# A Mamba mixer and a mixture of experts on eight cores: step matrix with B's columns, one-column z operations, later high parts and plain matrices, mean subtracted by TensorE

## The chip, the cores and the metric

The program runs on the 8 cores of one Trainium2 chip, two dies of four cores. Each core works alone; no data passes between them. A time is the device time of the slowest core in microseconds, the median over runs. The profile is of one execution; TensorE is PE in it, VectorE DVE, ScalarE ACT, GpSimd POOL, SyncE SP.

## The reference

```python
def _ssm_forward(hidden_states, z, ...):              # z = layernorm(x); hidden_states = ctx_1024
    x = einsum('ed,bld->bel', in_proj_w, hidden_states)
    u = silu(depthwise causal conv of 4 taps (x) + conv_b)          # 256 channels, 256 positions
    x_dbl = einsum('ke,bel->bkl', x_proj_w, u)        # 8 rows dt_lo, 16 rows B, 16 rows C
    delta = softplus(einsum('er,brl->bel', dt_proj_w, dt_lo) + dt_proj_b)
    # 16 states for each channel, over the positions:
    state = state * exp(delta * -exp(A_log)) + (delta * u) * B
    y = sum over states (state * C) + D * u
    return y * silu(z)

x = x + ssm(ctx_1024, layernorm(x))
h = layernorm(x)
# shared expert and 8 routed experts, each down(silu(gate(h)) * up(h)), H 256, I 512;
# top 2 of softmax(h @ wg.T), their weights normed to 1
x = x + experts(h)
```

The batch is 4, the sequence 256, H 256. `L0_xattn_conv_b` and `L0_xattn_D` are drawn anew.

## The kernel before, in words

A core owns one half of the positions of one batch row (128 positions, `OWN`); the core of the second half works over a window of 256 positions (`WIN`), so every core computes the window. Channels are two halves of 128 (`KH`), k = 0, 1. Everything is written out by hand: each engine has its own list of instructions, and semaphores tie them.

*Front.* SyncE issues the parameters, then x in two layouts, the two whole matrices of the shared expert, and raw matrix 0. TensorE runs eight fillers (`keep_warm`, matmuls on constants whose result nobody reads, L310 and L313), the input projection (L318), the product of the two low-rank matrices that makes `step_map` (L322; ScalarE copies it, L570) and the bias (L328). VectorE runs the conv taps (L782), two fillers following each; ScalarE makes the tanh of the conv (L573), VectorE u from it (L787). Then TensorE adds `step_map`ᵀu into the step sizes (L344, halves in the order (0,0), (1,0), (0,1), then B by matmuls of its own, L357, then (1,1)), the C rows (L362) and transposes u (L338). ScalarE takes the absolute value, exp, 1 + e and ln of the step size (L582 to L594); VectorE combines them to delta (L801, L807, L813) and delta times u (L819), writes B, transposed, into `b_t` (L795, L796) and the C rows (L860). SyncE sends the C rows to memory and fetches them back, spread over all partitions (`c_all`), in four groups. Eight fillers stand between the turning of u and that of delta (L366 to L369).

*Scans.* GpSimd multiplies the identity by B (`diag_b`, L721). Eight units: two channel halves times four groups of four states. For each, TensorE makes the drives (L391, eight matmul records), ScalarE the decays (L611, four exponentials), VectorE scans (L828; the first unit in two halves, L852), GpSimd multiplies by C (`parts`, L738; the last by VectorE, L837) and TensorE adds the states by transposes (L407). Drives have two buffers: drives(u+2) waits for scan u. Decays and states have three. The z operations are the norm of x: statistics on VectorE (L791, L868), negated mean and half variance (L873, L874, between the halves of the first scan, two columns each), log and exponential on ScalarE (L552, L557), a Newton step and the shifts on GpSimd (L705 to L716), tanh and z on ScalarE (L636, L639), their product on GpSimd (L745).

*Weights.* 27 matrices of 512 KB are used in the order of `ORDER`: gate and up of an expert, down two steps later. The two of the shared expert are used whole in fp32. The down matrices of steps 1, 3, 5 and 7 are plain: used as they are, loaded over `diag_b` once the last drive is made (L294). The other 21 (`SPLITS`) come into a ring of eight; ScalarE converts each to a high part (`split_hi`, L549) and GpSimd subtracts to a low part (`split_lo`, L729), and each product is hi·hi, lo·hi and hi·lo. SyncE issues the matrices in the order of use, and waits in its queue where it must: for the last drive ahead of a plain one, for a low part ahead of a raw one that reuses a buffer (L299). `HI_IN_UNIT` says after which units' decays ScalarE converts a part: 0, 2 and 6. Behind the scans it loads a table and converts until eight are done (L646 to L649); in the expert steps it converts up to three a step, to the count of `highs_by` (L679).

*Behind the scans.* y times the gate with its row sum (L844), the mean (L890), the subtraction (L894), statistics (L898, L900), x1 itself (L905). TensorE transposes the centred halves (L446), ScalarE copies them (L652), splits them (L657), loads the tanh table and enters the loop of nine expert steps: tanh (L666), the exponential of the routing (L670), the high part of the transposed hidden state (L677). VectorE does the routing and the gated and hidden products (L928 to L978). TensorE does gate and up of step 0 (L459), the logits (L451), gate and up (L479), the turn of the hidden state (L493), down (L522, plain ones L501). VectorE adds x1 (L983), SyncE stores.

## Time and profile before

| | us |
|---|---|
| median of 2 runs | 99.98 (98.53 and 101.42) |
| the profiled execution | 99.43 |
| its span, slowest core | 97.6 (cores 90.8 to 97.6) |
| PE, POOL, ACT, DVE busy | 86.9, 70.4, 60.0, 51.8 |

Spans run from the first to the last instruction of a core; the profiled execution's own time has what lies around it too.

### The profile page before, as it was taken

To read this page: it belongs to the slowest core of one execution; us is meant where nothing else is said; L and a number is where in the kernel's file an instruction comes from. 1 tells how busy PE (TensorE), PEld (TensorE's weight loads), DVE (VectorE), ACT (ScalarE), POOL (GpSimd) and SP (SyncE) were. 2 spreads that over 40 slices of the span, in tenths; PEclk is the share of its full clock that TensorE was granted. 3 is DMA by queue.
4 is the path that set the end of the run, shared out by engine and by line. 5 is a ranking of instruction groups with operands and counts; after the bars stand their busy time and mean duration, and the time that the engine had idled before them with its cause. 6 is when DMAs were issued, how large, how long until landed. Compare 5 with 4: busy or idle time off the path is not lost.

```text
span 97.6 us, 1324 instructions; the slowest of 8 cores (90.8 to 97.6 us)
## 1 busy us (share of the span) xinstructions
PE 86.9 (89%) x433; PEld 66.8 (68%) x433; DVE 51.8 (53%) x94; ACT 60.0 (61%) x107; POOL 70.4 (72%) x60
## 2 busy tenths in 40 slices
PE   4999999929994799997299999999999999999990
PEld 1376967617873689842143788988898888888970
DVE  1039365999547949976550599344415340525121
ACT  5047894990399990999682099986697571404300
POOL 2030179965860709999999999999999999997000
PEclk9999999996699759999966999999999999999999
DMA  1898800599999200019998999669999100000001
GB/s 22 173 213 267 290 16 23 93 144 367 337 307 346 112 0 0 0 17 339 371 260 243 331 309 304 200 198 299 341 290 342 44 0 0 0 0 0 0 0 54
DMA packets 5366, 16.23 MB, mean 166 GB/s; under 512 B 600, under 2 KB 1256, under 8 KB 5360
## 3 DMA queue, kind: packets, MB, share of 16 engines
q1 hardware_dynamic: 5360, 16.16, 54.7%
q8 instruction: 3, 0.05, 0.2%
q14 instruction: 3, 0.02, 0.1%
HBM read 16.02 MB, written 0.14 MB: 165 GB/s over the span
## 4 chain that ended last, share of the span: by engine, by line
PE 80%; DMA 6%; issue 5%; DVE 4%; ACT 2%; SPq 0%; DVEq 0%; ACTq 0%
PE drives L391 15%; PE drives L479 12%; PE bank L479 11%; PE drives L310 8%; PE drives L522 7%; PE drives L501 7%; DMA w_raw<-weights 6%; PE bank L493 4%; PE drives L459 3%; PE bank L459 3%; PE bank L407 2%; PE bank L344 2%; PE drives L318 1%; PE drives L322 1%; ACT w_hi L549 1%
## 5 line engine op out<-in xcount | busy, mean ns | idle before, releaser
L729 POOL TENSOR_TENSOR w_lo<-w_raw,w_hi 128x1024 fp32r<-128x1024 f32 (+1 forms) x22 | 49.5, 2292 | 0.0
L549 ACT CAST w_hi<-w_raw 128x1024 fp32r<-128x1024 f32 x21 | 21.7, 1054 | 4.9 <-DMA w_raw<-weights 4.9
L391 PE MATMUL drives<-diag_b,du_t 128*128 128x256 f32 x64 | 18.1, 441 | 2.5 <-issue 2.5
L828 DVE TENSOR_TENSOR_SCAN state<-decay,drives 128x1024 f32<-128x1024 f32 x7 | 15.9, 2279 | 5.0 <-PE drives L391 2.8
L391 PEld LDWEIGHTS drives<-diag_b,du_t 128*128 128x128 f32 x64 | 13.7, 221 | 5.2 <-issue 3.1
L962 DVE SCALAR_TENSOR_TENSOR decay<-decay,drives 128x512 f32<-128x512 f32 x9 | 6.2, 686 | 16.8 <-ACT decay L666 16.7
L738 POOL TENSOR_TENSOR part<-state,c_all 128x512 f32<-128x512 f32 x7 | 8.9, 1270 | 8.1 <-DVE state L828 3.9
L611 ACT ACTIVATE decay<-bank,a_neg 128x255 f32<-128x255 f32 x32 | 12.2, 498 | 1.4 <-PE bank L376 1.4
L666 ACT ACTIVATE decay<-drives,half_scale 128x512 f32<-128x512 f32 x9 | 6.2, 692 | 10.2 <-PE drives L479 9.3
L310 PE MATMUL drives<-filler 128*128 128x512 bf16 (+1 forms) x39 | 10.7, 414 | 1.7 <-DVE filler L776 1.4
L721 POOL TENSOR_TENSOR diag_b<-par,b_t 128x512 f32<-128x512 f32 (+1 forms) x10 | 8.3, 868 | 1.2 <-DVE b_t L796 1.2
L310 PEld LDWEIGHTS drives<-filler 128*128 128x128 bf16 x39 | 3.8, 106 | 5.8 <-issue 1.7
L501 PE MATMUL drives<-diag_b,hid_hi 128*128 128x256 f32 x32 | 7.6, 379 | 0.0
L970 DVE SCALAR_TENSOR_TENSOR state<-decay,wts,bank 128x512 f32<-128x512 f32 x9 | 6.7, 748 | 0.4
L561 ACT ACT_TABLE_LOAD x5 | 6.4, 1283 | 0.8 <-PEq L1031 0.7
L501 PEld LDWEIGHTS drives<-diag_b,hid_hi 128*128 128x128 f32 x32 | 5.8, 190 | 0.6
L479 PE MATMUL drives<-w_hi,xc_hi 128*128 128x512 f32 x16 | 5.8, 441 | 0.0
L407 PEld LDWEIGHTS bank<-par,part 128*128 128x128 f32 x32 | 4.2, 151 | 2.0 <-DVE part L837 0.9
L493 PE MATMUL bank<-par,state 128*128 128x128 f32 x36 | 5.4, 272 | 0.0
L407 PE MATMUL bank<-par,part 128*128 128x128 f32 x32 | 5.0, 288 | 0.4 <-DVE part L837 0.4
L782 DVE SCALAR_TENSOR_TENSOR conv<-drives,par,conv 128x256 f32<-128x256 f32 x6 | 2.6, 478 | 5.1 <-ACT conv L567 5.0
L493 PEld LDWEIGHTS bank<-par,state 128*128 128x128 f32 x36 | 4.4, 140 | 1.1
(135 smaller groups left out, 132.8 us busy)
## 6 DMA issues: line engine op xcount, KB each, us to landing
w_raw<-weights SPq DMA_DIRECT2D x21, 512.0 KB, 7.1
diag_b<-weights SPq DMA_DIRECT2D x4, 512.0 KB, 6.7
w_whole<-weights SPq DMA_DIRECT2D x2, 512.0 KB, 8.0
c_all<-c_wire SPq DMA_DIRECT2D x4, 256.0 KB, 7.8
par<-params SPq DMA_DIRECT2D x1, 262.5 KB, 3.1
xz_sb<-xz SPq DMA_DIRECT2D x1, 256.0 KB, 6.1
xo_sb<-xo SPq DMA_DIRECT2D x1, 128.0 KB, 4.5
out<-result SPq DMA_DIRECT2D x1, 128.0 KB, 1.7
```

What stands on the lines that cost most here:

```text
L310: nc.tensor.matmul(bank_of[:, 0:cols], filler[:, 0:P], filler[:, 0:cols], start=True, stop=True)
L391: mm = nc.tensor.matmul(to[:, :, b, :], du_t[:, k, b, :], diag_b[:, b, first:first + some, :], start=(b == 0), stop=True, skip_group_check ...
L407: mm = nc.tensor.matmul(ps_y[k][:, 0:P], part[u % 2][:, n, :], ident, start=False, stop=(g == GROUPS - 1 and n == NG - 1), is_transpose=Tr ...
L479: mm = nc.tensor.matmul(out_bank, x[:, k, :], w[s][:, k * I:(k + 1) * I], start=(t == 0), stop=(t == len(todo) - 1))
L493: mm = nc.tensor.transpose(ps_hid[i % 2][:, c * P:(c + 1) * P], hid[i % 2][:, c * P:(c + 1) * P], ident)
L501: mm = nc.tensor.matmul(ps_out, hid_hi[i % 2][:, c, :].bitcast(F32), w_down[PLAIN_DOWNS.index(i)][:, c * H:(c + 1) * H], start=False, stop ...
L549: nc.scalar.copy(w_hi[j % SPLIT][:, :], w_raw[j % RAW][:, :]).then_inc(w_hi_done, 1)
L611: ins = nc.scalar.activation(decay[u % RING][:, n, 1:], ps_delta[k][:, 1:WIN], ACT.Exp, scale=a_neg[:, c:c + 1])
L721: ins = nc.gpsimd.tensor_tensor(diag_b[:, b, first:first + some, :], ident.unsqueeze(1).to_broadcast([P, some, P]), b_t[:, b, first:first ...
L729: return nc.gpsimd.tensor_tensor(w_lo[j % SPLIT][:, nc_cols], w_raw[j % RAW][:, nc_cols], w_hi[j % SPLIT][:, nc_cols].bitcast(F32), ALU.su ...
L738: nc.gpsimd.tensor_tensor(part[u % 2][:, :, :], state[u % RING][:, :, OWN:], c_all[:, g * NG:(g + 1) * NG, :], ALU.mult).then_inc(part_don ...
L828: nc.vector.tensor_tensor_scan(state[u % RING][:, :, :].rearrange("p n t -> p (n t)"), decay[u % RING][:, :, :].rearrange("p n t -> p (n t ...
```

## The change

SyncE fetches the four plain matrices three places later. ScalarE's conversions within the units go from units 0, 2 and 6 to units 3 and 6, and behind the scans it converts to five parts in all, not eight; the loop of the expert steps takes the others. Its table load moves from unit 2 to unit 3, the exponential of A ahead of the tanh of the conv. `step_map` is laid out by channel half with 16 columns of B's weights behind the first half's, so that the first half's step matmuls give B too (144 columns), and B's own matmuls go; VectorE reads B after ScalarE has read the step size (same bank). The first half's two step matmuls come together, then the C rows, then the second half's. The C rows are copied ahead of the first step sum. Ten fillers and not eight at the start, three and not twelve between the taps, none ahead of the turn of delta. The negated mean and half variance of z are made one column at a time, four operations ahead of the first scan. z comes first and tanh of z is one operation on both halves. At the end x1 is made and transposed, and the negated mean, spread over 128 columns, is added by a matmul with the identity; the statistics are those of x1. Removed tensors and semaphores are left out below.

```diff
@@ -63,9 +63,11 @@
+SENT_LATE = 3
...
+FETCH = sorted(range(MATS), key=lambda n: n + (SENT_LATE - 0.5 if n in PLAIN else 0))
@@ -78,7 +80,8 @@
-HI_IN_UNIT = [1, 0, 1, 0, 0, 0, 1, 0]
+HI_IN_UNIT = [0, 0, 0, 1, 0, 0, 1, 0]
+HI_FIRST = 5
@@ -141,7 +143,7 @@
-        step_map = sb("step_map", [P, KH, H])
+        step_map = sb("step_map", [P, KH, KH, P + NS])
@@ -211,10 +210,11 @@
-        ps_step = [bank[at][:, 0:BLOCKS * P].rearrange("p (b c) -> p b c", b=BLOCKS) for at in (4, 7)]
+        ps_step_b = bank[4][:, 0:BLOCKS * (P + NS)].rearrange("p (b c) -> p b c", b=BLOCKS)
+        ps_bt = ps_step_b[:, :, P:]
+        ps_step = [ps_step_b[:, :, 0:P], bank[7][:, 0:BLOCKS * P].rearrange("p (b c) -> p b c", b=BLOCKS)]
...
-        ps_bt = bank[6][:, H:H + BLOCKS * NS]
@@ -279,8 +279,9 @@ SyncE
-            for n, (i, m) in enumerate(ORDER):
-                if n == FIRST_MATS:
+            for at, n in enumerate(FETCH):
+                i, m = ORDER[n]
+                if at == FIRST_MATS:
@@ -310,7 +311,7 @@ TensorE
-            keep_warm(8)
+            keep_warm(10)
@@ -327,9 +328,9 @@
-            for k, j in TAP_ORDER:
-                pe.wait_ge(taps_done[k], j)
-                keep_warm(2, cols=3 * P)
+            for k in range(KH):
+                pe.wait_ge(taps_done[k], DC - 1)
+                keep_warm(2 - k, cols=3 * P)
@@ -340,33 +341,26 @@
+                cols = P + NS if k == 0 else P
                 for b in range(BLOCKS):
-                    mm = nc.tensor.matmul(ps_step[k][:, b, :], u2[:, half, b * P:(b + 1) * P], step_map[:, half, k * P:(k + 1) * P],
-                                          start=False, stop=(half == KH - 1), skip_group_check=True)
+                    mm = nc.tensor.matmul((ps_step[1] if k else ps_step_b)[:, b, :], u2[:, half, b * P:(b + 1) * P],
+                                          step_map[:, half, k, 0:cols], start=False, stop=(half == KH - 1), skip_group_check=True)
...
+            pe.wait_ge(b_cols_done, 1)
             pe.wait_ge(u_done, 1)
             add_step(0, 0)
-            add_step(1, 0)
             pe.wait_ge(u_done, KH)
             add_step(0, 1).then_inc(dtp_done, 1)
             pe.wait_ge(par2_in, 16)
-            for b in range(BLOCKS):
-                for k in range(KH):
-                    mm = nc.tensor.matmul(ps_bt[:, b * NS:(b + 1) * NS], u2[:, k, b * P:(b + 1) * P], xp_w[:, k, NS:],
-                                          start=(b == 0 and k == 0), stop=(k == KH - 1), skip_group_check=True)
-            mm.then_inc(bt_done, 1)
-            add_step(1, 1).then_inc(dtp_done, 1)
             for k in range(KH):
                 mm = nc.tensor.matmul(ps_xdbl[0:NS, 0:OWN], xp_w[:, k, 0:NS], u2[:, k, OWN:], start=(k == 0), stop=(k == KH - 1))
             mm.then_inc(xdbl_done, 1)
+            add_step(1, 0)
+            add_step(1, 1).then_inc(dtp_done, 1)
             turn_u(0)
             turn_u(1)
-            keep_warm(2)
-            for step in (exp_done, q_done, t_done):
-                pe.wait_ge(step, 1)
-                keep_warm(2)
@@ -436,14 +430,25 @@
+            def turn_x1(k):
+
+                pe.wait_ge(x1_done, k + 1)
+                nc.tensor.matmul(ps_xct[k][:, 0:P], x1[:, k * P:(k + 1) * P], ident, start=True, stop=False, is_transpose=True,
+                                 skip_group_check=True)
+
+            def centre(k):
+
+                pe.wait_ge(mean_done, 1)
+                nc.tensor.matmul(ps_xct[k][:, 0:P], mean_down[:, :].to_broadcast([P, P]), ident, start=False, stop=True,
+                                 skip_group_check=True).then_inc(xct_done, 1)
+
+            turn_x1(0)
             keep_warm(1)
             pe.wait_ge(gated_y_done, KH)
-            keep_warm(2)
-            for k in range(KH):
-                pe.wait_ge(xc_done, k + 1)
-                nc.tensor.transpose(ps_xct[k][:, 0:P], xc[:, k * P:(k + 1) * P], ident).then_inc(xct_done, 1)
+            keep_warm(1)
+            centre(0)
+            turn_x1(1)
+            centre(1)
@@ -567,7 +572,9 @@ ScalarE
-            nc.scalar.mul(step_map[:, :, :], ps_map, 0.5).then_inc(map_done, 1)
+            nc.scalar.mul(step_map[:, :, :, 0:P], ps_map.rearrange("p h (k c) -> p h k c", k=KH), 0.5).then_inc(map_done, 1)
+            act.wait_ge(par2_in, 16)
+            nc.scalar.activation(a_neg[:, :], a_log, ACT.Exp).then_inc(a_exp_done, 1)
...
             tables("natural_log_exp_and_others")
-            act.wait_ge(par2_in, 16)
-            nc.scalar.activation(a_neg[:, :], a_log, ACT.Exp).then_inc(a_exp_done, 1)
@@ -627,24 +632,23 @@
-                if u == 2:
+                if u == GROUPS - 1:
                     tables("exp_and_others")
                 if u == GROUPS:
-                    act.wait_ge(shift_done, 2)
+                    act.wait_ge(shift_done, 1)
...
                     for half in range(KH):
-                        nc.scalar.activation(tanh_z[:, half, :], xz_sb[:, half, 0:OWN], ACT.Tanh, bias=shift[:, half:half + 1],
-                                             scale=half_root[:, half:half + 1]).then_inc(tanh_z_done, 1)
-                    for half in range(KH):
-                        nc.scalar.activation(z[:, half, :], xz_sb[:, half, 0:OWN], ACT.Identity, bias=whole_shift[:, half:half + 1],
+                        nc.scalar.activation(z[:, half, :], xz_sb[:, half, 0:OWN], ACT.Identity, bias=shift[:, half:half + 1],
                                              scale=root[:, half:half + 1]).then_inc(z_done, 1)
+                    act.wait_ge(z_done, KH)
+                    nc.scalar.activation(tanh_z[:, :, :], z[:, :, :], ACT.Tanh, scale=0.5).then_inc(tanh_z_done, 1)
...
             tables("natural_log_exp_and_others")
-            while split < SPLIT:
+            while split < HI_FIRST:
@@ -688,7 +692,7 @@ GpSimd
-            nc.gpsimd.tensor_scalar(live_half[:, :], live, 0.5, None, ALU.mult).then_inc(live_done, 1)
+            nc.gpsimd.tensor_scalar(step_map[:, :, 0, P:], xp_w[:, :, NS:], 0.5, None, ALU.mult).then_inc(b_cols_done, 1)
@@ -710,10 +714,7 @@
-                nc.gpsimd.tensor_scalar(half_root[:, :], r, 0.5, None, ALU.mult).then_inc(zn_link, 1)
-                pool.wait_ge(zn_link, 4)
-                nc.gpsimd.tensor_tensor(shift[:, :], neg_mean[:, :], half_root[:, :], ALU.mult).then_inc(shift_done, 1)
-                nc.gpsimd.tensor_tensor(whole_shift[:, :], neg_mean[:, :], r, ALU.mult).then_inc(shift_done, 1)
+                nc.gpsimd.tensor_tensor(shift[:, :], neg_mean[:, :], r, ALU.mult).then_inc(shift_done, 1)
@@ -790,10 +791,11 @@ VectorE
-            dve.wait_ge(bt_done, 1)
-            dve.wait_ge(live_done, 1)
-            nc.vector.tensor_scalar(b_t[:, 0, :], ps_bt[:, 0:NS], live_half[:, :], None, ALU.mult)
-            nc.vector.tensor_scalar(b_t[:, 1, :], ps_bt[:, NS:], 0.5, None, ALU.mult).then_inc(b_t_done, 1)
+            dve.wait_ge(abs_done, 1)
+            nc.vector.tensor_scalar(b_t[:, 0, :], ps_bt[:, 0, :], live, None, ALU.mult)
+            nc.vector.tensor_copy(b_t[:, 1, :], ps_bt[:, 1, :]).then_inc(b_t_done, 1)
+            dve.wait_ge(xdbl_done, 1)
+            nc.vector.tensor_scalar(c_rows[:, :], ps_xdbl[0:NS, 0:OWN], 0.5, None, ALU.mult).then_inc(c_rows_done, 1)
@@ -856,8 +858,6 @@
             step_sum(0)
-            dve.wait_ge(xdbl_done, 1)
-            nc.vector.tensor_scalar(c_rows[:, :], ps_xdbl[0:NS, 0:OWN], 0.5, None, ALU.mult).then_inc(c_rows_done, 1)
@@ -867,11 +867,13 @@
             ins.then_inc(zmv_done, 1)
+            dve.wait_ge(zmv_done, 1)
+            for k in range(KH):
+                nc.vector.tensor_scalar(neg_mean[:, k:k + 1], mv[:, k, 0:1], -1.0, None, ALU.mult)
+                ins = nc.vector.tensor_scalar(neg_half_v[:, k:k + 1], mv[:, k, 1:2], EPS, -0.5, ALU.add, ALU.mult)
+            ins.then_inc(vneg_done, 1)
             dve.wait_ge(zeros_set, 1)
             first_scan(0)
-            dve.wait_ge(zmv_done, 1)
-            nc.vector.tensor_scalar(neg_mean[:, :], mv[:, 0:KH, 0], -1.0, None, ALU.mult)
-            nc.vector.tensor_scalar(neg_half_v[:, 0:KH], mv[:, 0:KH, 1], EPS, -0.5, ALU.add, ALU.mult).then_inc(vneg_done, 1)
             step_total(1)
@@ -884,26 +886,30 @@
             last_parts()
+            def x1_half(k):
+
+                at = slice(k * P, (k + 1) * P)
+                dve.wait_ge(gated_y_done, k + 1)
+                nc.vector.tensor_tensor(x1[:, at], ps_y[k][:, 0:P], xo_sb[:, at], ALU.add).then_inc(x1_done, 1)
+
+            def x1_stats(k):
+
+                dve.wait_ge(x1_done, k + 1)
+                nc.vector.bn_stats(stats[:, KH + k, :], x1[:, k * P:(k + 1) * P]).then_inc(x1_stats_done, 1)

+            x1_half(0)
+            x1_stats(0)
             gated_y(1)
...
-            nc.vector.tensor_scalar(mean[:, :], y_sum[:, 1:2], sum0[:, :], 1.0 / H, ALU.add, ALU.mult).then_inc(mean_done, 1)
-            dve.wait_ge(mean_done, 1)
-            for k in range(KH):
-                at = slice(k * P, (k + 1) * P)
-                nc.vector.scalar_tensor_tensor(out=xc[:, at], in0=ps_y[k][:, 0:P], scalar=mean[:, :], in1=xo_sb[:, at],
-                                               op0=ALU.subtract, op1=ALU.add).then_inc(xc_done, 1)
-            for k in range(KH):
-                dve.wait_ge(xc_done, k + 1)
-                nc.vector.bn_stats(stats[:, KH + k, :], xc[:, k * P:(k + 1) * P]).then_inc(xc_stats_done, 1)
+            nc.vector.tensor_scalar(mean_down[:, :], y_sum[:, 1:2], sum0[:, :], -1.0 / H, ALU.add, ALU.mult).then_inc(mean_done, 1)
+            x1_half(1)
+            x1_stats(1)
...
-            for k in range(KH):
-                at = slice(k * P, (k + 1) * P)
-                ins = nc.vector.tensor_tensor(x1[:, at], ps_y[k][:, 0:P], xo_sb[:, at], ALU.add)
-            ins.then_inc(x1_done, 1)
```

## Rows read from the trace of the kernel before

**Rows 1.** Span and mean granted clock of two cores.

```profile
core 4: 95.8 us, clock 0.962
...
core 7: 97.6 us, clock 0.947
```

**Rows 2.** The page's strip of the granted clock, core 7, 40 slices, tenths.

```profile
PEclk9999999996699759999966999999999999999999
```

**Rows 3.** The chain that ended last, core 7: start, length (us), what.

```profile
16.41 0.48 ACT decay L611
...
18.14 0.93 DVE neg_mean L873
19.07 1.00 DVE neg_half_v L874
...
22.15 5.38 PE drives L391 x16
...
28.01 1.97 PE drives L391 x8
...
41.39 6.11 DMA w_raw<-weights
...
48.88 2.86 PE drives L459 x4
```

**Rows 4.** Waits of 12 to 47 us, core 7: total, times, longest (us).

```profile
DVE state L828 <- PE drives L391: 2.8, 2, 1.4
```

**Rows 5.** Timeline of VectorE, core 7: start, length, operation, [idle before, releaser].

```profile
20.84 1.21 DVE L852 TENSOR_TENSOR_SCAN state<-decay,drives 128x512 f32<-128x512 f32 x1
...
29.96 4.46 DVE L828 TENSOR_TENSOR_SCAN state<-decay,drives 128x1024 f32<-128x1024 f32 x2 [2.06 <-ACT decay L611]
...
41.08 2.29 DVE L828 TENSOR_TENSOR_SCAN state<-decay,drives 128x1024 f32<-128x1024 f32 x1
...
45.70 0.21 DVE L890 TENSOR_SCALAR mean<-y_sum,sum 128x1 f32<-128x1 f32 x1
```

**Rows 6.** Timeline of ScalarE, core 7, 7 to 52 us.

```profile
9.59 1.28 ACT L561 ACT_TABLE_LOAD   x1
...
11.54 0.39 ACT L582 ACTIVATE step_abs<-bank 128x256 f32<-128x256 f32 x1 [0.42 <-PE bank L344]
...
25.90 1.05 ACT L549 CAST w_hi<-w_raw 128x1024 fp32r<-128x1024 f32 x1 [4.01 <-DMA w_raw<-weights]
...
42.72 3.89 ACT L549 CAST w_hi<-w_raw 128x1024 fp32r<-128x1024 f32 x4
```

**Rows 7.** The chain that ended last on core 4.

```profile
16.98 0.47 ACT decay L611
...
48.69 1.96 PE drives L459 x4
```

**Rows 8.** Timeline of TensorE, core 7: the fillers.

```profile
1.44 3.59 PE L310 MATMUL drives<-filler 128*128 128x512 bf16 x8 [1.44 <-DVE filler L776]
...
8.04 2.12 PE L310 MATMUL drives<-filler 128*128 128x384 bf16 x12
...
13.81 1.89 PE L310 MATMUL drives<-filler 128*128 128x512 bf16 x8
```

**Rows 9.** Busy time in one stretch of core 7: length, VectorE busy (instructions), clock, DMA.

```profile
12.34:20.84 8.50, 6.76 (x17) 1.00 0.35 56
```

**Rows 10.** Timeline of core 1, 48.8 to 54.5 us.

```profile
48.89 0.16 ACT L670 ACTIVATE drives<-drives 128x8 f32<-128x8 f32 x1 [1.81 <-DVE drives L929]
...
49.87 0.69 ACT L666 ACTIVATE decay<-drives,half_scale 128x512 f32<-128x512 f32 x1 [0.82 <-PE drives L479]
...
53.03 0.75 DVE L970 SCALAR_TENSOR_TENSOR state<-decay,wts,bank 128x512 f32<-128x512 f32 x1
...
54.32 0.38 PE L493 MATMUL bank<-par,state 128*128 128x128 f32 x2
```

**Rows 11.** The page's costliest groups, core 7: busy, mean ns, idle time before.

```profile
L729 POOL TENSOR_TENSOR w_lo<-w_raw,w_hi 128x1024 fp32r<-128x1024 f32 (+1 forms) x22 | 49.5, 2292 | 0.0
```

20 lines of the change are left out of this document (8 added, 12 removed).

## The prediction

> **What bounds the kernel now.** I read the cores first. Core 7 is the slowest at 97.6 us with the lowest granted clock; core 4, 95.8 us, is the next that matters [rows 1]. The profiled execution took 99.43 us, so 1.83 us lie around the span of core 7; it is 0.55 us under the 99.98 us median of the two runs, and I sum against it. The strip of the granted clock shows three drops after the first rise, in slices 10 and 11, 14 and 15, and 21 and 22 [rows 2]: TensorE at 1.2 instead of 2.4 GHz, each behind a stretch in which it had waited.
>
> The chain that ended last [rows 3] goes through three stages. Up to about 21 us a dependent run through TensorE, ScalarE and VectorE makes the step sizes; in it stand two VectorE operations of two columns, 0.93 and 1.00 us. From 21 to 43 us eight scans run on VectorE, fed by TensorE (drives) and ScalarE (decays). Then the projections: TensorE without a gap to the end. In front of them stands no arithmetic: a weight transfer, issued at 41.39 us and landed 6.11 us later, its conversion, and only then the copy of the transposed input, so that the first projection starts at 48.88.
>
> The scans take 2.29 us each and should follow each other. They don't: VectorE waits twice for TensorE, 2.8 us in all [rows 4], because a unit of drives takes 2.69 us at the low clock (5.38 for two) against 1.97 at the high one [rows 3], and once 2.06 us for a decay [rows 5]. The decay was late because ScalarE, in order, sat 4.01 us on a high part whose weights had not landed, and then loaded a table, 1.28 us [rows 6].
>
> The projections end the same way on every undisturbed core: core 4 starts them at 48.69 [rows 7] and ends its span at 95.8, 47.1 us later.
>
> **The change part by part, times of core 7.**
>
> *Start.* Two more fillers ahead of the input projection. Eight take 3.59 us, 0.45 each, against 0.24 for the same eight at 13.81 [rows 8]; the clock rises about there. Bounds 0 (the parameters land late) and +0.9; I take +0.4, nearest to one filler at each level.
>
> *Step size.* The twelve fillers between the taps (2.12 us, until 10.16 [rows 8]) become three, so the first step matmuls need not queue behind them; the second half's are no longer in front of the first. That frees the step size about 0.5 us earlier, but ScalarE's table load ends at 10.87 [rows 6], 11.25 with the start's delay. The small exponential, 0.23 us, has moved ahead of it. So the absolute value starts at 11.25 and not 11.54: 0.3 gained. B's columns cost 16 more columns in four matmuls and take eight matmul records away; b_t comes at 11.7, 0.6 earlier, behind the absolute value (a new wait; behind it on VectorE stand the C rows, which gain all the same). The C rows leave for the wire 1.2 us earlier. No group waits on them now, so they are worth nothing.
>
> *Until the first scan's second half.* In 12.34 to 20.84 VectorE is busy 6.76 of 8.50 us [rows 9]. The z operations go from 1.93 us to four of one column. The rows have no such pair, but the mean, one column, takes 0.21 us [rows 5] beside a GpSimd without idle time [rows 11]. So 0.6 us, overlap counted (bounds 0.3 and 4.0, four times the 1.00 of the dearer two-column one). VectorE then has 5.4 us of work. The waits shrink too: eight fillers held the turn of delta until 15.70 (1.89 us from 13.81) [rows 8]; now it starts when delta is there, near 13.6, and the decays when ScalarE has done its last logarithm, 14.6 and not 16.03. VectorE becomes the limit: 11.7, plus 5.4, plus 0.8 of hand-overs gives 17.9 for the second half, against 20.84 [rows 5]. Gain 2.9 us.
>
> *Scans.* High part 1 moves from unit 2 to unit 6, part 0 from unit 0 to unit 3. Part 1's weights landed when ScalarE stopped waiting, at 25.9; at unit 6 ScalarE stands near 30. So the 4.01 us wait goes. The table load moves behind the decays of unit 3; the decays of unit 4 then end near 25.3, 0.3 ahead of need. Next late is the decay of unit 5, behind z and one tanh (0.92 and 0.45 us): 0.3 us. TensorE has no idle stretch like that ahead of 20.98, so I expect no drop and units of 1.8 to 1.97 us, below 2.29. From 17.9: second half 1.15, six scans of 2.27, wait 0.3, the gated product and its sum 0.6, gives the eighth scan at 33.6 and not 41.08. Of these 7.5 us, 2.9 are the front's.
>
> *Tail.* Behind the last scan (2.29, to 35.9) the parts, the transposes, the gated product and the mean stay: mean at 45.70 [rows 5] is 2.33 behind the scan's end. Half 0 of x1 is turned before; the mean is added by one fp32 matmul of 128 columns. This replaces subtraction then transpose. I get 3.36 us from the scan's end to the first projection: 39.3. Bounds 3.1 and 3.75 (the old order without ScalarE's wait). ScalarE has the table and three conversions left instead of five; four take 3.89 us [rows 6], so it is free at 37.6. The weights that it needs landed before 34. Those of part 7 are no longer behind a plain matrix that waits for the last drive. On core 7 that wait and the low clock behind it cost most: 48.88 becomes 39.3, 9.6 us, and the low clock, 2.86 for a pair that takes 1.96 [rows 3, 7], some 0.9 to 1.6 more (one or both of the first two).
>
> *Given back.* The conversions 5 to 7 land in step 0, behind the exponential of the routing at 48.89 on core 1 [rows 10], and ahead of the tanh of step 1 at 49.87. Three of 0.97 us push that tanh to 51.9: 2.0 us. Queued behind it on VectorE are the gated product, the rest of the routing and the hidden product, 53.03 to 53.78. TensorE needs this at 54.32. So 0.5 us are covered and TensorE stands 1.5 us. Bounds 0 and 2.5.
>
> *GpSimd.* Its 22 low parts are busy 49.5 us [rows 11]; two are halves of 1.28 us, so the twenty whole ones, which follow the last product by the states without a pause, take 47. They start near 34.4 and end at 81.4. Their last use is 1.5 us ahead of the last matmul, at 84 or 85; covered, with 3 us to spare. The later plain matrices pass SyncE's queue behind up to three raw ones and are used 10 us or more behind landing: nothing.
>
> *Sum.* Core 4 runs 0.57 us behind core 7 in front (16.98 against 16.41) [rows 3, 7] and becomes the slowest: 39.3 + 0.6 + 1.5 + 47.1 = 88.5, plus 1.8, is 90.3 us.
>
> **A rule against it.** The chain shows the two-column operations at 0.93 and 1.00 us [rows 3] and a one-column one takes 0.21 [rows 5], all beside a busy GpSimd. The Trainium skill, VectorE: DVE Perf Modes, "The TRN2 errata", says that SBUF operations pay a fixed latency per instruction, and its rules for authors ask to minimize the number of operations. By it four operations for two would double the price, which is the third rival's time, 93.7; by the one-column row it falls. I go with the row.
>
> **The rivals.**
> 1. *No stall in step 1*: the conversions fit into ScalarE's idle 0.82 us [rows 10] and the routing is done sooner. For it: ScalarE has gaps there. Against: three conversions are 2.9 us. 90.3 - 1.5 = 88.8. Chance 0.12.
> 2. *The clock drops once on the slowest core*, in the scans or at the new stall of 1.5 us. For: the drops now stand behind idle times of near 2 us. Against: 1.5 is shorter. A drop costs 1.4 (a wait for drives) to 1.7: 92.0. Chance 0.18. Two or three drops: 93.7 to 95.4, chance 0.07.
> 3. *One-column operations cost what two-column ones do*: 4.0 for 0.6 us, ahead of the first scan: 93.7. Chance 0.07. In this case the change doesn't do what it says at that place.
> 4. *Too few fillers*: seventeen are gone ahead of the drives. If TensorE's clock stays low over the whole scan stage, a unit costs 2.69 plus 0.85 for its transposes, 1.25 above the scan: six of them 7.5, so 97.8; with one more drop 99.4, no change (0.06). It goes on the other side if the low level reaches into the projections: each drop there costs 1.6, and from the third on the time is over 102, say 102.6 (0.05). For: the clock fell behind the wait ahead of 20.98. Against: that wait is what shrinks, and TensorE has work nearly all the time after it.
>
> **How the numbers follow.** Forecast 90.3 with chance 0.45, the rest as above. Faster by over 2%, below 98.0, are the forecast, rivals 1 to 3 and the drops: 0.89. Within 2%, about what a measurement of this kernel can tell from no change: 0.06. Slower: 0.05. The range reaches from the case without a stall and with a shorter start, 88.3, to three drops, 95.5.
>
> **What would show it.** Right: z operations of 0.2 us each and the first scan's second half near 17.9; no wait for weights on ScalarE among the scans; eighth scan near 33.6; first projection near 39.3 to 39.9; ScalarE idle ahead of the copy of the transposed input; a TensorE gap of 1.5 us at the turn of step 1; no drop in the strip between 6 us and the end. Wrong: a low clock at the drives, a scan that waits over 0.5 us, a projection that waits for a low part, or a front that gains under 2 us.

## The result: 0.921 of the time before

The changed kernel takes 91.12 us in the median of 11 runs, the kernel before 98.96 us in 10: ratio 0.9206, 95% interval 0.9170 to 0.9243. In the profiled execution (96.1 us) cores 0, 1, 6 and 7 were granted a clock of 0.81 from 45 us on, which no step of the change explains; the ratios leave such executions out, and I read the other four cores.

The cores of the changed kernel: span and mean granted clock.

```profile
core 2: 86.0 us, clock 1.000
core 3: 88.3 us, clock 0.981
core 4: 86.2 us, clock 1.000
core 5: 88.7 us, clock 0.981
```

These four come in two kinds, 2.3 to 2.5 us apart. With the 1.8 us around the span, 88.7 gives 90.5 us. Two windows of core 3 (length, then busy time and instructions of PE, PEld, DVE, ACT, POOL, granted clock, DMA share, GB/s) and rows of its TensorE show what sets the kinds apart.

```profile
4.00:9.90 5.90, 5.59 (x23) 3.43 (x21) 2.42 (x6) 2.41 (x7) 1.38 (x4) 1.00 0.93 251
9.90:13.40 3.50, 3.24 (x13) 2.48 (x13) 1.73 (x6) 2.33 (x6) 0.00 (x0) 0.51 0.42 140
```

```profile
5.68 1.46 PE L319 MATMUL drives<-par 128*128 128x259 f32 x4
...
9.25 0.50 PE L311 MATMUL drives<-filler 128*128 128x384 bf16 x2 [0.16 <-DVE conv L783]
10.16 0.50 PE L311 MATMUL drives<-filler 128*128 128x384 bf16 x1 [0.41 <-DVE conv L783]
10.59 2.26 PE L346 MATMUL bank<-step_map,u 128*128 128x144 f32 x8
...
51.08 0.66 PE L498 MATMUL bank<-par,state 128*128 128x128 f32 x4 [1.28 <-DVE state L976]
```

The input projection starts at 5.68 us on core 3 and the clock stands at its lower level from 9.9 to 13.4 us, just where the eight step matmuls run: 2.26 us. On core 2 the projection starts at 4.96, the clock stays full, and the same eight take 1.24 us:

```profile
9.44 1.24 PE L346 MATMUL bank<-step_map,u 128*128 128x144 f32 x8
```

There is a third kind. On cores 6 and 7 the low level lasts 6.8 us, until 16.1:

```profile
9.30:16.00 6.70, 6.32 (x26) 5.08 (x26) 3.73 (x12) 4.08 (x10) 2.65 (x5) 0.50 0.41 148
```

From 45 us on these two can't be compared. But in the profiles of four experiments below such a drop goes with a mean clock of 0.962, and a short one with 0.977 to 0.981. By this mark it sits in the timed executions of the changed kernel too: cores at 0.962 span 89.0 to 89.3 us there, and one of them (89.3) is the slowest in the execution of 91.12 us.

Before, no core dropped near 10 us. There all eight dropped first between 21.4 and 23.7 us. That drop is not behind the wait for weights: on core 7 it came at 22.5, and that wait ended at 25.90 [rows 6]. TensorE had waited just before, for delta times u:

```profile
20.98 0.44 PE L376 MATMUL bank<-par,delta_t 128*128 128x128 f32 x2 [1.60 <-DVE du_t L819]
```

Three cores dropped again near 33 us, behind the late decays, and two between 47 and 50 us [rows 2]. All of these are gone: from 16.1 us on no core drops to the lower level while it works.

VectorE on core 3, the rows that answer to [rows 5]:

```profile
16.96 0.15 DVE L872 TENSOR_SCALAR neg_mean<-mv 128x1 f32<-128x1 f32 x1
17.03 0.14 DVE L873 TENSOR_SCALAR neg_half_v<-mv 128x1 f32<-128x1 f32 x1
...
17.22 1.22 DVE L854 TENSOR_TENSOR_SCAN state<-decay,drives 128x512 f32<-128x512 f32 x1
...
19.20 1.21 DVE L854 TENSOR_TENSOR_SCAN state<-decay,drives 128x512 f32<-128x512 f32 x1
20.33 13.37 DVE L830 TENSOR_TENSOR_SCAN state<-decay,drives 128x1024 f32<-128x1024 f32 x6
...
34.23 2.29 DVE L830 TENSOR_TENSOR_SCAN state<-decay,drives 128x1024 f32<-128x1024 f32 x1
...
38.44 0.21 DVE L906 TENSOR_SCALAR mean_down<-y_sum,sum 128x1 f32<-128x1 f32 x1
```

The four operations on z take 0.26 us together, and seven and a half scans follow each other without one wait: 15.0 us from the first scan's second half to the eighth. The first projection starts at 39.64 us, 5.41 behind the eighth scan's start. ScalarE on the same core, beside [rows 6] and [rows 10]:

```profile
12.88 0.39 ACT L587 ACTIVATE step_abs<-bank 128x256 f32<-128x256 f32 x1 [1.02 <-PE bank L346]
...
35.87 2.94 ACT L554 CAST w_hi<-w_raw 128x1024 fp32r<-128x1024 f32 x3
39.23 0.60 ACT L656 COPY xc_t<-drives 128x128 f32<-128x128 f32 x2 [0.42 <-PE drives L442]
...
44.30 2.94 ACT L554 CAST w_hi<-w_raw 128x1024 fp32r<-128x1024 f32 x3
47.13 0.69 ACT L670 ACTIVATE decay<-drives,half_scale 128x512 f32<-128x512 f32 x1
```

It now waits 0.42 us for the centred input, where before the input waited for a conversion and its weights. The other three conversions stand ahead of the tanh of step 1, and TensorE waits 1.28 us at 51.08 for the hidden state, which it transposes there (the turn of step 1, L498). From the first projection to this turn it takes 11.44 us, where core 1 took 10.01 before, from this row to the turn at 54.32 [rows 10]: 1.43 us given back.

```profile
44.31 1.95 PE L459 MATMUL drives<-w_whole,xc_t 128*128 128x512 f32 x4 [0.91 <-ACT xc_t L652]
```

### The profile page after: what moved, and what is told of

Same layout as the page of the kernel before. It is cut to its first block, busy times and chain, and to the rows that moved or that the text cites. A ratio compares the mean times of both kernels' runs of the same rounds, so it can differ in the third digit from the quotient of the medians.

```text
span 94.3 us, 1280 instructions; the slowest of 8 cores (86.0 to 94.3 us)
## 1 busy us (share of the span) xinstructions
PE 88.1 (93%) x413; PEld 69.7 (74%) x413; DVE 49.8 (53%) x94; ACT 59.6 (63%) x106; POOL 69.8 (74%) x58
## 4 chain that ended last, share of the span: by engine, by line
PE 83%; DVE 8%; ACT 4%; issue 3%; DVEq 0%; ACTq 0%
PE drives L385 16%; PE bank L484 10%; PE drives L484 10%; PE drives L506 9%; PE drives L527 9%; PE drives L311 8%; PE bank L498 5%; PE bank L346 4%; PE bank L401 4%; DVE conv L783 3%; ACT w_hi L554 2%; PE drives L464 2%; PE bank L464 2%; PE drives L358 1%; DVE state L976 1%
## 5 line engine op out<-in xcount | busy, mean ns | idle before, releaser
L385 PE MATMUL drives<-diag_b,du_t 128*128 128x256 f32 x64 | 15.4, 386 | 0.7 <-issue 0.7
L830 DVE TENSOR_TENSOR_SCAN state<-decay,drives 128x1024 f32<-128x1024 f32 x7 | 15.7, 2281 | 0.0
L385 PEld LDWEIGHTS drives<-diag_b,du_t 128*128 128x128 f32 x64 | 11.6, 190 | 2.8 <-issue 1.3
L311 PE MATMUL drives<-filler 128*128 128x512 bf16 (+1 forms) x23 | 8.3, 491 | 2.1 <-DVE filler L777 1.4
L506 PE MATMUL drives<-diag_b,hid_hi 128*128 128x256 f32 x32 | 9.1, 437 | 0.0
L506 PEld LDWEIGHTS drives<-diag_b,hid_hi 128*128 128x128 f32 x32 | 6.8, 223 | 1.0
L498 PE MATMUL bank<-par,state 128*128 128x128 f32 x36 | 6.3, 306 | 0.6 <-DVE state L976 0.6
L311 PEld LDWEIGHTS drives<-filler 128*128 128x128 bf16 x23 | 2.4, 116 | 5.9 <-issue 2.2
L498 PEld LDWEIGHTS bank<-par,state 128*128 128x128 f32 x36 | 5.0, 154 | 2.1 <-DVE state L976 1.0
L484 PE MATMUL drives<-w_hi,xc_hi 128*128 128x512 f32 x16 | 6.4, 482 | 0.0
L484 PE MATMUL bank<-w_lo,xc_hi 128*128 128x512 f32 x16 | 5.6, 433 | 0.0
L484 PE MATMUL drives<-w_lo,xc_hi 128*128 128x512 f32 x16 | 5.6, 433 | 0.0
```

What stands on the lines that cost most here:

```text
L311: nc.tensor.matmul(bank_of[:, 0:cols], filler[:, 0:P], filler[:, 0:cols], start=True, stop=True)
L385: mm = nc.tensor.matmul(to[:, :, b, :], du_t[:, k, b, :], diag_b[:, b, first:first + some, :], start=(b == 0), stop=True, skip_group_check ...
L484: mm = nc.tensor.matmul(out_bank, x[:, k, :], w[s][:, k * I:(k + 1) * I], start=(t == 0), stop=(t == len(todo) - 1))
L498: mm = nc.tensor.transpose(ps_hid[i % 2][:, c * P:(c + 1) * P], hid[i % 2][:, c * P:(c + 1) * P], ident)
L506: mm = nc.tensor.matmul(ps_out, hid_hi[i % 2][:, c, :].bitcast(F32), w_down[PLAIN_DOWNS.index(i)][:, c * H:(c + 1) * H], start=False, stop ...
L830: nc.vector.tensor_tensor_scan(state[u % RING][:, :, :].rearrange("p n t -> p (n t)"), decay[u % RING][:, :, :].rearrange("p n t -> p (n t ...
```

## The experiments

Twelve kernels, each timed beside the kernel before; ratios are to it, so the changed kernel stands at 0.921. "First projection to result" is from the start of the first projection to VectorE's last addition: 46.1 us in the changed kernel, and 44.5 to 44.6 before on the six cores without a drop there. "Theory" and "rival" are the two outcomes written down ahead of each run.

Four of the twelve (the change alone that moves the high parts, the old units, the mean by VectorE, and all of it) ran on a chip where the kernel before took 100.69 us; beside the others it took 98.96 to 99.75. Ratios there come out about 0.01 lower for the same time: the mean by VectorE has 0.910 at 91.22 us.

### The change alone that moves the high parts, put into the kernel before

```diff
-HI_IN_UNIT = [1, 0, 1, 0, 0, 0, 1, 0]
+HI_IN_UNIT = [0, 0, 0, 1, 0, 0, 1, 0]
+HI_FIRST = 5
...
-            while split < SPLIT:
+            while split < HI_FIRST:
```

> The kernel before with one part of the change alone: high parts in units 3 and 6 of the scans instead of 0, 2 and 6, and five instead of eight ahead of the first projection. Theory: the wait for the weights among the scans (2.1 us on VectorE) goes and with it one clock drop on some cores, three conversions instead of five behind the scans bring the first projection about 2 us nearer to the last scan, and the stall of step 1 gives back 1.4: together 2.5 to 4.4 us, 95 to 97, ratio 0.955 to 0.975. Rival (VectorE's own work, that is the two operations on z of 1 us each and the order of the first unit, is what made the gain): ratio 0.985 or more.

Measured 94.15 us (93.95 to 94.41), ratio 0.940 (0.930 to 0.950): more than the theory's most (0.955), and the rival (0.985) is out. All eight spans lie between 91.5 and 92.1 us, where before they ran from 90.8 to 97.6. VectorE on core 2:

```profile
18.49 0.94 DVE L874 TENSOR_SCALAR neg_mean<-mv 128x2 f32<-128x2 f32 x1
19.34 1.08 DVE L875 TENSOR_SCALAR neg_half_v<-mv 128x2 f32<-128x2 f32 x1
...
21.19 1.21 DVE L853 TENSOR_TENSOR_SCAN state<-decay,drives 128x512 f32<-128x512 f32 x1
...
25.63 11.26 DVE L829 TENSOR_TENSOR_SCAN state<-decay,drives 128x1024 f32<-128x1024 f32 x5 [1.05 <-PE drives L392]
```

One clock drop near 22 us is left on five of the eight cores, and no second or third. So three lines give 6 of the 8 per cent by the ratio and 4.8 of the 7.8 us by the times, and they help the slowest core most. Most of the rest stands ahead of and among the scans. The first projection comes at 43.48 us on this core and at 39.64 on core 3 of the changed kernel: 2.0 us of this are there at the second half of the first scan (21.19 against 19.20), 1.2 come up to the eighth scan (1.05 of it the wait for drives above, at the low clock), and 0.6 between that and the projection (6.05 against 5.41).

### The old units in the changed kernel

```diff
-HI_IN_UNIT = [0, 0, 0, 1, 0, 0, 1, 0]
+HI_IN_UNIT = [1, 0, 1, 0, 0, 0, 1, 0]
```

> The changed kernel with its high parts in units 0, 2 and 6 of the scans again, as before, in place of 3 and 6 (five ahead of the first projection as in the changed kernel). Theory: ScalarE meets the conversion of unit 2 before its weights have landed (26.05 us on core 3) and waits there about 4 us; the decays of unit 3 are ready at 28.6 where its scan started at 24.75, VectorE waits 3 to 4 us and all behind it is as much later; one conversion fewer behind the scans gives nothing back, since the mean is late by as much; TensorE's idle time may cost a clock drop (1.4 us). Time 94.5 to 96, ratio 0.96. Rival (the wait was hidden behind the drives of that unit, GpSimd's diagonals or the rows of C): a wait of VectorE under 1 us, time within 1 us, ratio 0.915 to 0.93.

The three timed runs beside the profile took 96.68, 97.28 and 97.51 us, ratio 0.970 (0.955 to 0.984): theory, and 1.3 us dearer than its upper end of 96. In the profiled execution only cores 0, 1 and 3 ran undisturbed (more on it at the end). ScalarE and then VectorE on core 0:

```profile
24.21 1.05 ACT L554 CAST w_hi<-w_raw 128x1024 fp32r<-128x1024 f32 x1 [4.13 <-DMA w_raw<-weights]
```

```profile
26.85 2.29 DVE L830 TENSOR_TENSOR_SCAN state<-decay,drives 128x1024 f32<-128x1024 f32 x1 [3.67 <-ACT decay L616]
29.73 2.29 DVE L830 TENSOR_TENSOR_SCAN state<-decay,drives 128x1024 f32<-128x1024 f32 x1 [0.59 <-ACT decay L616]
32.84 4.46 DVE L830 TENSOR_TENSOR_SCAN state<-decay,drives 128x1024 f32<-128x1024 f32 x2 [0.82 <-PE drives L385]
```

The 4.13 us on ScalarE become 3.67 on VectorE, then 0.59 behind the table load, then a clock drop (28.9 to 32.4 us) and 0.82 for late drives: one wait and its followers.

### z two columns at a time, at the new place

```diff
-            for k in range(KH):
-                nc.vector.tensor_scalar(neg_mean[:, k:k + 1], mv[:, k, 0:1], -1.0, None, ALU.mult)
-                ins = nc.vector.tensor_scalar(neg_half_v[:, k:k + 1], mv[:, k, 1:2], EPS, -0.5, ALU.add, ALU.mult)
+            nc.vector.tensor_scalar(neg_mean[:, :], mv[:, 0:KH, 0], -1.0, None, ALU.mult)
+            ins = nc.vector.tensor_scalar(neg_half_v[:, 0:KH], mv[:, 0:KH, 1], EPS, -0.5, ALU.add, ALU.mult)
```

> The four one-column operations on z's mean and variance become the two two-column operations of the kernel before, at their new place behind the first half of the first scan's inputs. Theory: beside a busy GpSimd each two-column operation takes about 1 us (0.93 to 1.08 in the profile of before), so the pair takes about 2.0 us where the four take 0.26; every later scan and the end come 1.7 us later on every core: ratio to before 0.938 where the changed kernel has 0.921. Rival (the width doesn't matter, the place does): the pair takes 0.3 us or less here and the time stays within 0.3 us, ratio 0.918 to 0.924.

Measured 91.89 us (90.89 to 92.05), ratio 0.928 (0.918 to 0.937), an interval that holds the changed kernel's 0.921 and ends just under the theory's 0.938. The trace decides. The pair took 0.22 us on cores 0, 2, 4, 6 and 7, and 0.86 and 1.03 us on cores 5 and 3 (on core 1 the scan waited for a decay). Core 0, then core 5:

```profile
16.39 0.21 DVE L871 TENSOR_SCALAR neg_mean<-mv 128x2 f32<-128x2 f32 x1
16.51 0.15 DVE L872 TENSOR_SCALAR neg_half_v<-mv 128x2 f32<-128x2 f32 x1
16.61 1.22 DVE L854 TENSOR_TENSOR_SCAN state<-decay,drives 128x512 f32<-128x512 f32 x1
...
17.10 0.88 DVE L871 TENSOR_SCALAR neg_mean<-mv 128x2 f32<-128x2 f32 x1
17.89 0.16 DVE L872 TENSOR_SCALAR neg_half_v<-mv 128x2 f32<-128x2 f32 x1
```

GpSimd on core 5, two multiplications of the identity by B, 1.04 us each:

```profile
16.92 2.04 POOL L722 TENSOR_TENSOR diag_b<-par,b_t 128x512 f32<-128x512 f32 x2
```

The long one started inside GpSimd's operation and ended (17.98) just behind that operation's end (about 17.95). On the five cores with 0.22 us the first of the pair began 0.85 us into such a multiplication and had little left to wait for. Of the one-column operations none waited: in the profiles of the changed kernel and of the nine experiments that keep them and ran undisturbed there are 320, 67 of them began well inside one of these multiplications, and all took 0.14 to 0.16 us. The Trainium skill, SBUF — State Buffer, "Who interferes with whom", says that a VectorE `tensor_scalar` that uses two ports shares a pair with GpSimd, and that whoever comes first holds it for the whole instruction; the trace agrees, with 0.03 us between the two ends. So neither theory nor rival was right as put: two columns wait for the rest of the GpSimd operation that they fall into, and that can be short; one column doesn't wait. In the kernel before both waited (0.93 and 1.00 us in [rows 3], 0.94 and 1.08 on core 2 of the first experiment), on all eight cores and each until 0.02 to 0.03 us behind the end of a GpSimd multiplication; at the new place two columns lose much on two cores of eight.

### The mean by VectorE

```diff
+            dve.wait_ge(mean_done, 1)
+            for k in range(KH):
+                at = slice(k * P, (k + 1) * P)
+                nc.vector.scalar_tensor_tensor(out=xc[:, at], in0=ps_y[k][:, 0:P], scalar=mean_down[:, :], in1=xo_sb[:, at],
+                                               op0=ALU.add, op1=ALU.add).then_inc(xc_done, 1)
...
-                nc.tensor.matmul(ps_xct[k][:, 0:P], x1[:, k * P:(k + 1) * P], ident, start=True, stop=False, is_transpose=True,
-                                 skip_group_check=True)
+                pe.wait_ge(xc_done, k + 1)
+                nc.tensor.transpose(ps_xct[k][:, 0:P], xc[:, k * P:(k + 1) * P], ident).then_inc(xct_done, 1)
```

> VectorE subtracts the mean again, one pass for each half of the columns, and TensorE only transposes. Theory: from the mean to the first projection 1.2 us become 1.5 to 1.7 (two passes of 0.35 us, the second beside the first transpose), everything behind moves by 0.3 to 0.5 us, ratio 0.924 to 0.926, which the times can't tell from the changed kernel but the trace can. Rival (ScalarE's conversions hide it): mean to first projection stays at 1.2 us.

Measured 91.22 us (91.17 to 91.24), ratio 0.910 (0.899 to 0.922): no difference by time, as the theory said of the times. In the trace, on core 3:

```profile
36.34 0.21 DVE L899 TENSOR_SCALAR mean_down<-y_sum,sum 128x1 f32<-128x1 f32 x1
36.59 0.61 DVE L903 SCALAR_TENSOR_TENSOR xc<-bank,mean_down,xo_sb 128x128 f32<-128x128 f32 x2
```

The projection follows at 37.78: 1.44 us behind the mean, where the changed kernel has 1.20 (38.44 to 39.64). The matmul is worth 0.24 us, just under the theory's 0.3 to 0.5.

### Eight high parts ahead of the projection

```diff
-HI_FIRST = 5
+HI_FIRST = 8
```

> All eight high parts are again made before the first projection, three of them moved ahead of it. Theory: xc_t and the first projection come 2.94 - 0.42 = 2.5 us later (three conversions less the time in which ScalarE was idle there), the three that pushed the tanh of step 1 are gone and with them 1.4 us between the first projection and the turn of step 1; the end comes 1.1 us later, ratio 0.932. Rival (GpSimd's low parts alone set the end): the end moves by the delay of the low parts only, that is not at all, and the time stays within 0.3 us, ratio 0.918 to 0.924.

The ratio is 0.945 (0.937 to 0.952), from executions of 93.36 and 93.37 us (the median of all four is 94.61), worse than the theory's 0.932. TensorE on core 0 and, behind the dots, on core 5:

```profile
40.02 1.95 PE L464 MATMUL drives<-w_whole,xc_t 128*128 128x512 f32 x4 [2.42 <-ACT xc_t L656]
...
42.69 3.05 PE L464 MATMUL drives<-w_whole,xc_t 128*128 128x512 f32 x4 [2.42 <-ACT xc_t L656]
```

The projection starts 7.72 us behind the eighth scan's start and not 5.41, so 2.3 us later; the turn of step 1 follows in 9.99 us, the stall is gone. From first projection to result it is 44.6 us and not 46.1. That is the theory, net 0.8 us. What it lacked is the price of TensorE's new wait of 2.42 us: on core 5 the clock fell to half from 43.4 to 46.8 us and cost 1.7 us more. Core 5 spanned 91.6 us and set the time; the run at 93.36 us had a core at 91.6 too. The stall of the changed kernel is the cheaper place for the three conversions.

### The stall of step 1 taken away, twice

The routing ahead of the tanh (first diff), or one conversion instead of three in step 0 (second):

```diff
+                    if i >= 1:
+                        next(routing, None)
                     dve.wait_ge(tanh_done, i + 1)
...
-                    next(routing, None)
+                    if i == 0:
+                        next(routing, None)
```

```diff
+    if i == 0:
+        return HI_FIRST + 1
     return min(len(SPLITS), SPLIT + sum(n <= PLACE[i, UP] + (i >= 2) for n in SPLITS))
```

> The changed kernel, with the rest of the routing ahead of VectorE's wait for the tanh of step 1 instead of behind it. Theory: TensorE's gap of 1.3 us ahead of the turn of step 1 comes of three things in a row, three conversions, then that tanh, then 1.8 us of routing queued behind it; with the routing made during the conversions the hidden product of step 1 starts some 1.8 us earlier and the gap is gone. Time 1.4 us below the changed kernel's 91.1, so 89.7 (ratio 0.906 to before). Rival: GpSimd's low parts, which end only about 0.2 us ahead of their last use once the gap is gone, take its place: the gap goes, a wait of TensorE for a low part comes, and the time stays at 90.8 to 91.1.

> The changed kernel with one conversion in step 0 and the other two in later steps. Theory: it is the conversions that make the tanh of step 1 late; one of 0.97 us fits before the gate of step 1 is done, so the tanh starts at most 0.2 us late and the gap ahead of the turn goes: 89.7. Rival: VectorE's routing is what is late, however early the tanh: gap of 1 us or more stays, 90.7 or more. Second rival: the parts converted later make GpSimd wait and its low parts end later than needed: gain under 0.7 us.

Measured 90.95 us, ratio 0.926 (0.920 to 0.932), and 90.71 us, ratio 0.922 (0.912 to 0.932). The stall went in both: the turn of step 1 follows the first projection by 10.0 us. But from first projection to result it is still 46.1 us. In the first kernel this is the rival. In the second the gain is under 0.7 us, as its second rival had it, but not for its reason, since GpSimd waits for nothing there either: the same two waits came. TensorE on core 4 of the first kernel:

```profile
74.06 0.74 PE L484 MATMUL bank<-w_lo,xc_hi 128*128 128x512 f32 x2 [0.54 <-POOL w_lo L730]
...
81.09 0.74 PE L527 MATMUL drives<-w_lo,hid_hi 128*128 128x256 f32 x4 [0.43 <-POOL w_lo L730]
```

GpSimd's low parts run without a pause, here on core 4 of the first kernel:

```profile
36.21 47.15 POOL L730 TENSOR_TENSOR w_lo<-w_raw,w_hi 128x1024 fp32r<-128x1024 f32 x20
```

Counted matmul by matmul from the first projection, against core 3 of the changed kernel, TensorE's lead shrinks from 1.44 to 0.69 us at the first of these places, and to nothing at the second.

### One low part shared with VectorE

With the routing moved, VectorE makes 896 of the 1024 columns of low part 12 in its idle time behind step 2.

```diff
+                if j == 12:
+                    pool.wait_ge(v_lo_done, 1)
+                    split_lo(j, P, MAT - P).then_inc(w_lo_done, 1)
...
+                if i == 3:
+                    dve.wait_ge(w_hi_done, 13)
+                    nc.vector.tensor_tensor(w_lo[12 % SPLIT][:, :MAT - P], w_raw[12 % RAW][:, :MAT - P],
+                                            w_hi[12 % SPLIT][:, :MAT - P].bitcast(F32), ALU.subtract).then_inc(v_lo_done, 1)
```

> As the run with the rest of the routing moved ahead of the tanh of step 1, and VectorE, which waits for ScalarE after step 2, makes seven eighths of the thirteenth low part, so that GpSimd's chain of low parts is 2.0 us shorter from there. Theory (the low parts took over as the limit when the stall of step 1 went: two waits of 0.54 and 0.43 us on them in the last 15 us): both waits are gone and the end comes 1.0 to 1.4 us earlier than in the changed kernel, ratio 0.907 to 0.911, first projection to result 44.7 to 45.1 us where it was 46.1. Rival (TensorE's own work after the turn sets the end, and the waits were slack): first projection to result stays at 46.0 or more, ratio 0.918 to 0.924. VectorE and GpSimd may hinder each other while both write: then the next low parts take over 2.36 us and the gain is smaller.

Measured 89.86 us (89.79 to 89.93), ratio 0.909 (0.904 to 0.914), and 45.0 us from first projection to result: theory. So stall and low parts are two limits one behind the other, and a gain needs both to go. The gain is 1.1 us and not 1.4, because GpSimd's low part beside VectorE's stretched (VectorE, then GpSimd, both on core 4):

```profile
54.85 1.47 DVE L995 TENSOR_TENSOR w_lo<-w_raw,w_hi 128x896 fp32r<-128x896 f32 x1
```

```profile
55.33 3.25 POOL L731 TENSOR_TENSOR w_lo<-w_raw,w_hi 128x1024 fp32r<-128x1024 f32 x1
58.53 2.41 POOL L731 TENSOR_TENSOR w_lo<-w_raw,w_hi 128x1024 fp32r<-128x1024 f32 x1
```

3.25 us against 2.41: 0.84 of the 1.9 us saved (2.39 less 0.48 for the remaining columns) is lost again, and at the second of the two places TensorE still loses 0.4 us of its lead.

### The front: twelve fillers beside the taps, eight at the start

```diff
-            for k in range(KH):
-                pe.wait_ge(taps_done[k], DC - 1)
-                keep_warm(2 - k, cols=3 * P)
+            for k, j in TAP_ORDER:
+                pe.wait_ge(taps_done[k], j)
+                keep_warm(2, cols=3 * P)
```

```diff
-            keep_warm(10)
+            keep_warm(8)
```

> The changed kernel with the twelve fillers between the taps back. Theory: the drop of the granted clock near 10 us, which six of eight cores of the changed kernel show and none of before did there, comes of the fillers taken away. With them back no core drops there; the step matmuls start about 0.4 us later behind the fillers but take 1.2 us and not 2.2, so the slow cores gain 0.5 to 0.8 us and a core that had no drop loses 0.5. Time 90.3 to 90.7. Rival: the drop comes of the later input projection (ten fillers) or of the few-row matmuls behind it and stays: then the fillers only cost, 91.5.

> The changed kernel with eight fillers at the start and not ten. Theory: at the low clock two fillers are 0.85 us in front of the input projection (4.83 to 5.68 us on six of eight cores), all on the path, so a core with a late rise gains 0.85 us: 90.3. Rival: the clock then rises later or falls more often, and what the fillers cost comes back in the projection and the step matmuls: 91.0 or more.

> Twelve warm-keeping matmuls beside the taps and eight at the start in place of ten. Theory (the clock drop near 10 us and the longer start are two separate losses of 1.3 and 0.85 us on the slowest core): no drop on any core, input projection from 4.8 us on all of them, the slowest core 0.8 us below the run with the twelve alone: 88.8 us, ratio 0.904. Rival (what counts is when the clock first becomes full, which the first matmuls only shift): the clock becomes full later for want of the two, the input projection runs longer at half speed, and the time stays at 89.5 to 89.9, ratio 0.911 to 0.915.

The twelve alone: 89.67 us, ratio 0.912 (0.908 to 0.917), clock 0.999 or 1.000 on all cores: the theory, and 0.6 us better than its 90.3, which had not reckoned with the cores that stay low for 6.8 us. Core 3 in the window of the drop, beside the row of the result's first section:

```profile
9.90:13.40 3.50, 3.50 (x26) 2.54 (x25) 2.03 (x8) 2.66 (x6) 0.00 (x0) 1.00 0.33 118
```

The eight alone: 89.91 us, ratio 0.915 (0.909 to 0.921). All eight cores drop (clock 0.979 to 0.981), but the input projection starts at 4.8 us, so the slowest span is 88.0. Both together: 88.93 us (88.91 to 89.39), ratio 0.901 (0.895 to 0.908), spans of 86.4 to 87.1, no drop: the theory's 88.8, and the rival's 89.5 to 89.9 is out. So the two losses add. The theory's start time was right too (4.83 us); the clock rises between 5.1 and 6.8 us, later than the theory had it, and this spreads the cores by 0.8 us at the absolute value.

### All of it

Both front edits, the routing and the shared low part together.

> Four edits together: twelve matmuls beside the taps, eight at the start, routing ahead of the tanh of step 1, one low part shared with VectorE. Theory: they act on separate losses, so that the gain of the last two (1.1 us from first projection to result) adds to the 88.9 us of the first two: 87.8 us, ratio 0.890, below the changed kernel by 3.3 us. Rival (they share one loss, or the low parts bind again because the front is earlier): 88.5 us or more, ratio 0.897 or more.

Measured 89.32 us (88.85 to 89.70), ratio 0.891 (0.878 to 0.905), beside a kernel before at 100.69 us on that chip. The ratio is the theory's 0.890, on the chip where ratios come out about 0.01 lower; by its time it isn't below the 88.93 of the front edits, and that is the rival's number. The interval holds both, so the run doesn't settle it. The rival's reason is out: no wait on a low part is in the trace. Two windows of core 0:

```profile
38.00:50.00 12.00, 12.00 (x59) 9.05 (x58) 8.25 (x27) 10.32 (x16) 11.89 (x6) 1.00 0.85 245
50.00:65.00 15.00, 15.00 (x72) 12.79 (x72) 6.33 (x8) 10.23 (x13) 15.00 (x8) 0.84 0.86 255
```

The granted clock stood at 0.81 for 15 us on cores 0 to 3 and for 5 us on cores 4 to 7. First projection to result took 46.6 us on the first four and 45.3 on the others; the latter is near the 45.0 expected. All six runs have mean clocks of 0.965 to 0.991 on every core; the profile of the kernel with the mean by VectorE, on the same chip, has no such stretch. But the kernel before with the high parts moved, on that chip, has one of 5 us, on cores 4 and 5. Core 4:

```profile
52.00:56.50 4.50, 3.32 (x21) 2.76 (x21) 3.70 (x12) 4.22 (x7) 4.50 (x3) 0.81 0.87 275
```

TensorE is busy 3.32 of 4.50 us there, so a TensorE without idle time isn't needed for it. What brings it on stays open; a run of the front edits alone on that chip would tell more. The lowest median measured is theirs, 88.93 us, below both kernels.

## Why the prediction was right, and where its steps were not

The forecast was 90.3 us in 88.3 to 95.5; measured 91.12. Step by step, on core 3:

- *Start*: +0.4 forecast, +0.85 measured on six of eight cores (5.68 against 4.83). It was two fillers at the low level, the upper bound. The term was also too small by its own words: one filler at each level (0.45 and 0.24) makes 0.69. The eight-filler run gives the time back.
- *Absolute value*: 11.25 forecast (11.8 with the 0.6 of the sum), 12.88 measured; 10.72 on core 2. The step "so I expect no drop" weighed only TensorE's idle time among the scans. The fourth rival had seventeen missing fillers as its cause, but put the low level at the drives. It came at the step matmuls, which goes against "no drop in the strip between 6 us and the end", and lasts 3.4 us; they take 1.0 us longer, and the kernel without it 1.4 us less in all by the medians (89.67), 0.8 by the ratios. On two of the eight cores it lasts 6.8 us. The twelve-filler run shows the cause, and the eight-filler run, in which all cores drop, takes the ten fillers at the start out as one.
- *z operations*: 0.6 forecast, 0.26 measured. The row of one column was the right guide. The Trainium skill, VectorE: DVE Perf Modes, "The TRN2 errata", would have four dearer than two; where nothing waits that is so by 0.04 us (0.26 against the pair's 0.22), nowhere near the doubling. Why the row was right the prediction did not know: the price before was GpSimd's operation, waited out.
- *From B to the second half of the first scan*: 6.2 forecast, 5.9 measured. But B came late, and so the front as a whole gained 1.5 to 1.6 us on the slow cores (second half at 19.20 on core 3 and 19.93 on core 7, where it stood at 20.84 on the core summed and 21.42 on the latest), not 2.9: under the 2 us that were named as a sign of a wrong forecast. Only cores 2 and 4 gained about 4. *Scans*: 15.7 forecast, 15.0 measured; the 0.3 for the decay of unit 5 didn't come, nor any other wait. *Tail*: 5.7 forecast from the eighth scan's start, 5.4 measured.
- *First projection*: 39.9 forecast, 39.64 measured. That is luck in part, not five right terms: 1.0 us too late in front, against three terms that were 0.3, 0.7 and 0.3 too dear.
- *Given back in step 1*: 1.5 forecast, 1.43 measured.
- *GpSimd*, "covered, with 3 us to spare": wrong. The low parts end at 83.1 us, not 81.4, and the last but one, done at 80.7, is used at 80.95: 0.2 us to spare (rows below). It cost nothing only because the stall stood in front of it. So the first rival, 88.8 for no stall, was mispriced: without it two kernels stayed at 46.1 us behind the first projection.
- *Second rival*, a drop in the scans or at the stall: none at either place. *Third*: excluded, by 0.26 us for 4.0.
- *Sum*: 88.5 for the span; 88.7 in the profile, 89.3 on the slowest core of the execution of 91.12 us.

GpSimd and TensorE on core 3:

```profile
35.97 47.12 POOL L730 TENSOR_TENSOR w_lo<-w_raw,w_hi 128x1024 fp32r<-128x1024 f32 x20
...
80.95 0.64 PE L527 MATMUL drives<-w_lo,hid_hi 128*128 128x256 f32 x4
```

What made the large gain is shown from both sides. Three lines of the change in the kernel before take it to 0.940; its old units in the changed kernel put back 5 to 6 us. Besides the wait of 2.06 us and the conversions behind the scans, it takes one or two clock drops off the slowest cores. What the appended columns of B, the reordered step matmuls and the later fetch of the plain matrices give by themselves was not run.

## What to carry to other kernels

When an in-order engine waits for data that nobody needs yet, move that work behind what is needed: here the wait, the late decays and the second and third clock drop went together, and the slowest of eight cores gained most. Before counting a removed stall as gain, look for the next engine that runs without a pause, and at how late its results are used. A short VectorE operation that ends with GpSimd's operation beside it is waiting, so change its width or its moment and not its work.

## What the hardware did that was not expected

- The clock fell near 10 us with TensorE busy 5.59 of the 5.90 us before, part of it on matmuls with weights of eight rows and one, and with waits of 0.16 and 0.41 us. Cores 2 and 4, with the same waits, had reached the full clock at 4.2 and 4.6 us instead of 5.8 to 7.4 (estimates from the lengths of their first matmuls, since the profile gives 1.00 there although a filler takes 0.45 us and not 0.24) and did not fall. Twelve fillers there kept all cores up; which property of them matters was not separated.
- A wait of 2.42 us brought a drop on core 5 and none on seven others of the same run.
- A fp32 subtraction on VectorE with both inputs in SBUF held a GpSimd subtraction back by 0.84 us.
- In the profiled execution of the old units, five cores ran 275 to 441 us with TensorE busy 98 or 99% of the time, and the page of the slowest shows matmuls of 128 by 256 at 1706 ns each, where the same row of core 0 has 413. The other three cores finished in 90 to 95 us. The cause is open.

```profile
L385 PE MATMUL drives<-diag_b,du_t 128*128 128x256 f32 x64 | 86.7, 1706 | 0.0
```
